# VectorE's gate of batch 2 is put ahead of the last batch's second tile

**Profiler page.** How to read it: one execution, slowest core, us unless ns; L and a number is a source line. 1 busy time by engine, 2 the same in 40 slices (tenths; PEclk the granted TensorE clock), 3 DMA queues, 4 the chain that set the end, 5 groups by cost and what they waited for, 6 DMA issues and landing times.

```text
span 89.3 us, 2077 instructions
## 1 busy us (share of the span) xinstructions
PE 84.8 (95%) x690; PEld 82.6 (93%) x690; DVE 69.6 (78%) x176; ACT 56.8 (64%) x157; POOL 65.8 (74%) x108
## 2 busy tenths in 40 slices
PE   5989999999999999999999999999999999989980
PEld 5957799999999999999999999999999999979970
DVE  0367989679999499889979978497759756899980
ACT  1405346927835879997897694958673849909700
POOL 6450075286999999899989989999988993786700
PEclk9999999999999999999999999999999999999999
DMA  2899998000000000000000000001100020000396
GB/s 27 266 341 389 394 415 341 8 7 0 0 4 0 11 0 0 4 0 0 0 7 0 0 0 0 0 0 73 52 0 0 14 107 7 4 0 0 118 377 210
DMA packets 4188, 7.09 MB, mean 79 GB/s; under 512 B 465, under 2 KB 1873, under 8 KB 4050
## 3 DMA queue, kind: packets, MB, share of 16 engines
q1 hardware_dynamic: 3744, 6.69, 20.9%
q10 hardware_dynamic: 434, 0.28, 1.0%
HBM read 4.87 MB, written 2.10 MB: 78 GB/s over the span
## 4 chain that ended last, share of the span: by engine, by line
PE 82%; POOL 5%; DMA 3%; DVE 3%; ACT 2%; issue 2%; POOLq 0%; ACTq 0%
PE ps_y L369 7%; PE ps_y L382 6%; PE ps_v L299 6%; PE ps_v L303 6%; PE ps_v L301 6%; PE ps_q L303 5%; PE ps_q L299 5%; PE ps_q L301 5%; PE ps_x L238 4%; PE ps_k L289 4%; PE ps_k L292 4%; PE ps_k L290 4%; PE ps_t L339 3%; PE ps_x L351 3%; PE ps_s L395 3%; DMA x_all<-in_x 3%
## 5 line engine op out<-in xcount | busy, mean ns | idle before, releaser
L931 POOL TENSOR_TENSOR rstd<-ve,minus_half 128x2 f32<-128x2 f32 x8 | 5.6, 696 | 8.5 <-ACT nm L783 8.2
L979 POOL TENSOR_TENSOR x_all<-x_all,gob 128x512 f32<-128x512 f32 x8 | 10.2, 1281 | 0.6
L941 POOL TENSOR_SCALAR xhat<-x_all,rstd,nmr 128x256 f32<-128x256 f32 x14 | 8.5, 613 | 2.1 <-PE ps_x L238 1.8
L508 DVE BATCH_NORM_STATS2 st<-x_all 128x6 f32<-128x256 f32 x16 | 5.9, 412 | 3.6 <-DMA x_all<-in_x 3.6
L382 PE MATMUL ps_y<-ctx_bd,eq 128*128 128x136 f32 x64 | 8.7, 279 | 0.0
L520 DVE SCALAR_TENSOR_TENSOR xt_lo<-ps_x,xt_hi 128x512 fp32r<-128x512 f32 x8 | 5.5, 692 | 3.7 <-ACT xt_hi L753 3.7
L968 POOL TENSOR_SCALAR yhat<-y,rstd,nmr 128x256 f32<-128x256 f32 x14 | 7.7, 556 | 0.7
L382 PEld LDWEIGHTS ps_y<-ctx_bd,eq 128*128 128x128 f32 x64 | 8.0, 190 | 0.0
L289 PE MATMUL ps_k<-xt_hi,wk_hi 128*128 128x256 f32 x28 | 7.9, 304 | 0.0
L547 DVE TENSOR_REDUCE qmax<-ps_q 128x32 f32<-128x512 f32 x8 | 5.4, 675 | 3.2 <-PE ps_q L303 3.2
L766 ACT ACTIVATE ek<-ps_k,nkmax 128x256 f32<-128x256 f32 x16 | 7.5, 478 | 0.6 <-DVE nkmax L537 0.6
(11 more groups left out here) (181 smaller groups left out, 288.2 us busy)
## 6 DMA issues: line engine op xcount, KB each, us to landing
out<-x_all SPq DMA_DIRECT2D x7, 256.0 KB, 2.2
x_all<-in_x SPq DMA_DIRECT2D x1, 1024.0 KB, 8.5
gate_bc<-in_cond SPq DMA_DIRECT2D x1, 1024.0 KB, 9.3
x_all<-in_x SPq DMA_DIRECT2D x2, 256.0 KB, 4.0
emb_sb<-in_emb_W SPq DMA_DIRECT2D x1, 512.0 KB, 6.0
x_all<-in_x SPq DMA_DIRECT2D x1, 512.0 KB, 6.1
wk_raw<-in_Wk SPq DMA_DIRECT2D x1, 256.0 KB, 3.2
wv_raw<-in_Wv SPq DMA_DIRECT2D x1, 256.0 KB, 4.8
```

The source lines that it names most:

```text
L508: dve.bn_stats(st1[:, b, t, :], x_all[:, b, t, :]).then_inc(st1_done, 1)
L941: ins = nc.gpsimd.tensor_scalar(xhat[:, t, :], x_all[:, b, t, :], rstd1[:, b, t:t + 1], nmr1[:, b, t:t + 1], ALU.mult, ALU.add)
L979: nc.gpsimd.tensor_tensor(x_all[:, b, :, :], x_all[:, b, :, :], gob[:, :].unsqueeze(1).to_broadcast([P, T, D]), ALU.add).then_inc(xres_don ...
```

**Old kernel.**

| what | value |
|---|---|
| time, median of 3 runs | 90.89 us (90.69 to 91.08) |
| time of the profiled execution | 90.99 us |
| its span | 89.3 us |
| TensorE busy | 84.8 us (95%) |
| VectorE busy | 69.6 us (78%) |
| ScalarE busy | 56.8 us (64%) |
| GpSimd busy | 65.8 us (74%) |
| granted TensorE clock | 1.0 of full speed |

**Computes.**

```python
xn = layer_norm(x, norm_g, norm_b)
q = (xn @ Wq + bq).reshape(B, T, H, dh)
k = (xn @ Wk + bk).reshape(B, T, H, dh)
v = (xn @ Wv + bv).reshape(B, T, H, dh)
q = softmax(q, axis=-1)            # over the 16 features of a head
k = softmax(k, axis=1)             # over the tokens
ctx = einsum('bnhd,bnhl->bhdl', k, v)
y = einsum('bnhd,bhdl->bnhl', q, ctx).reshape(B, T, D)
emb_out = silu(emb) @ emb_W + emb_b            # emb = gate_msa = cond
scale, shift = split(emb_out, 2, axis=-1)
h = layer_norm(y, sn_g, sn_b) * (1.0 + scale) + shift
h = silu(h) @ out_W + out_b
return x + gate_msa * h
```

**Modification.** In VectorE's list the gate of batch 2 (`gate_o(L - 5)`) moves up by two calls: from behind the first tile's `normalise_last` to a place right behind `split_s(L - 2)`, the low part of batch 5. No instruction is added or removed, and no other engine's list changes.

```diff
             variance_y(L - 1)
             scale_y_last(0)
             split_s(L - 2)
+            gate_o(L - 5)
             scale_y_last(1)
             normalise_last(0)
-            gate_o(L - 5)
             normalise_last(1)
             gate_o(L - 4)
             split_s(L - 1)
```

**Forecast.** TensorE was taken to set the time where the change acts, with VectorE's results ready just before use. Base 90.89 plus 0.26 us, from a delay of 0.20 to 0.33, gave 91.15 us, range 90.8 to 91.6.

**Effect.** Change in run time: +0.36%.

| what | before | after |
|---|---|---|
| time, median (lowest to highest) of 22 executions each, taken side by side | 91.06 us (90.67 to 91.31) | 91.38 us (90.95 to 91.76) |
| time of the profiled execution | 90.99 us | 91.72 us |
| its span | 89.3 us | 90.0 us |
| TensorE busy | 84.8 us (95%) | 86.0 us (96%) |
| VectorE busy | 69.6 us (78%) | 69.8 us (78%) |

The ratio is 1.0036, with a 95% interval of 1.0023 to 1.0050: the kernel is 0.33 us slower (0.21 to 0.46). The base of the prediction was the median of three executions, 90.89; the 22 beside the changed kernel gave 91.06.

A forecast was written before the change was run, and what follows sets the result against it.

The forecast's parts named there:

- TensorE bounds the end, and VectorE is only just ahead of it: At the last batches TensorE runs without a gap, 79.78 to 86.60; VectorE's results have 0.50, 0.40 and 0.13 us spare.
- The first wait: TensorE's load for the transposes of the first yhat_l: 81.75 instead of 81.59, 0.16 us late.
- The second wait: VectorE idles for GpSimd's power, s_lo of batch 6 ends 0.33 us late; TensorE goes on at 83.79 at worst, not 83.46.
- The two don't add: On TensorE the delays at yhat_l and s_lo overlap by 0.16 us: 0.20 to 0.33 us late in all.
- The stores may hide some of it: At the end, GpSimd's sum of batch 2 and the train of stores start only 0.15 us later, perhaps hiding some delay.
- strongest slowdown: VectorE's 0.33 us reaches the end in full and the final stores queue for another 0.2 us, giving 91.45 us.
- No way to a gain: No wait in the rows ends sooner by the earlier gate; faster by over 0.5% was given 0.05.

**Why the prediction was right.**

The change makes the kernel 0.33 us slower (0.21 to 0.46) because TensorE, which sets the time at the end, now waits twice for VectorE: its stretch from the transposes of batch 6 to its last matmul is 7.08 us where it was 6.82, and from there to the end of the span it is 2.67 and 2.66 us. It waits for `yhat_l`, the normalised tile of the last batch that it transposes, and for `s_lo` of batch 6, the low part of the operand of that batch's output product. The moved gate no longer fills the time in which VectorE waits for GpSimd (which raises the variance to the power -0.5), so `s_lo`, the later of the two, ends 0.29 us later. The prediction was 0.26 us, 91.15 us on a base of 90.89. A second measurement of 12 executions gave 0.17 us (0.02 to 0.34), with a stretch of 7.11 us.

- **TensorE bounds the end, and VectorE is only just ahead of it.** Right. The prediction read 0.50 us spare at the first `yhat_l`. With the gate cut in two and one half ahead of the second tile (0.33 us) the stretch was 6.86 us and the time that of before (ratio 1.0005, 0.9991 to 1.0020); with two gates (1.20 us) TensorE idled 0.57 us at that place, and the kernel took 0.94 us more. What goes beyond the spare time comes through, what stays below it is free. But the spare time was read too large: TensorE's load starts 0.12 us behind the end of the result even when TensorE is waiting for it, so only 0.38 of the 0.50 us is free. With two gates 1.19 - 0.38 = 0.81 us should come through, and the stretch grew by 0.80.
- **The first wait.** Right in kind, and a little small in size: the prediction had TensorE 0.16 us late, from a hand-over of 0.06 us between the end of `yhat_l` and the weight load. It was 0.12 us (82.10 to 82.22), and TensorE's two steps there took 0.21 us more. With this wait alone (the gate between the second tile's statistics and the first `yhat_l`) the stretch was 7.03 and, in a second run, 7.11 us.
- **The second wait.** Right in kind, with two sizes off that cancel. The prediction had `s_lo` of batch 6 late by 0.33 us, of which up to 0.13 us would be absorbed because TensorE asked for it that much later, and took 0.26 as the middle of 0.20 to 0.33 without working it out. The gate had filled VectorE's wait for GpSimd's power of 0.56 us; moved away, it left 0.22 us of idle time ahead of the second `yhat_l`, and `s_lo` of batch 6 was late by 0.29 us in the frame of before. The 0.13 us were the hand-over and not spare: in the changed kernel TensorE's load came 0.11 us behind `s_lo`. That 0.29 less next to nothing met 0.26 is in part luck. With this wait alone (the gate behind both `yhat_l`) TensorE lost 0.28 us, all at the product of batch 6; with half a gate ahead of the second tile `s_lo` was 0.06 late and TensorE 0.05.
- **The two don't add.** Right: each alone costs 0.21 to 0.29 us, both together 0.26 to 0.29, since a TensorE that is already late for the first reason waits less for the second.
- **The stores may hide some of it.** They did not: it is 2.66 and 2.67 us from TensorE's end to the end of the span. GpSimd's sum of batch 2, which opens the train of stores, started 0.05 us later and not 0.15. The prediction's strongest slowdown, final stores that queue for 0.2 us longer, did not happen either, but one step on it does: with the gate behind both `yhat_l` the train of stores opened 0.5 us nearer to TensorE's end, the last stores took 2.2 us instead of 1.9, the tail grew to 2.93 us, and that kernel took 0.68 us more than before.
- **No way to a gain.** Right. With the gate between the second tile's statistics and the first `yhat_l` the train of stores opened 0.44 us earlier than before, the tail stayed at 2.67 us, and the kernel was slower than before all the same (0.57 us in one measurement and 0.25 in another).
- **A shared memory port, which the prediction leaves out.** The gate now runs from 79.47 to 80.15, while GpSimd writes yhat of batch 6 from 79.06; that took 1.10 us, and 1.09 before, so it was not held up. By the Trainium skill (SBUF — State Buffer, Summary: rules for kernel authors) the one that issues second would be blocked where VectorE has two SBUF inputs and GpSimd reads SBUF. The gate has one input in PSUM and one in SBUF, and the trace agrees in so far as GpSimd wasn't slowed.

What stays open is the noise of the start. The four matmuls on wk_raw took 379 ns each in some executions and 634 in others with the same code, as the granted clock rose to full speed at 4.93 us in one trace and at 7.21 in another, and this lateness lasts to the end. Why it rose when it did, and whether the orders drew their starts by chance alone, isn't shown. The order with the gate between the second tile's statistics and the first `yhat_l` measured 0.57 us over before in 6 executions and 0.25 us in 12.

**What to carry to other kernels.**

An instruction that isn't on the critical path may be filling a wait: look at what its engine does in the gap it leaves (here GpSimd's power, 0.56 us) as well as at what it pushes back. For each result that the bounding engine takes, write down the time between its end and its use; that list (0.50, 0.40 and 0.13 us here) told the stretch of TensorE within 0.1 us for every order tried. Take the hand-over off each of them first (0.11 to 0.12 us here), which leaves 0.38, 0.28 and about nothing. Filling a wait that an engine already has is free, and even half an instruction at the right place can be, as the gate in two tiles showed.

**What the runs showed of the hardware.**

- A wait of TensorE is shown too short, or not at all. Where it lost 0.80 us the trace shows 0.57 us of idle time, where it lost 0.28 the chain of waits shows 0.05, and where it lost 0.21 there is none: only the steps are longer (0.37 for 0.22 us), and the product right behind them as well (0.30 for 0.24 us).
- From the end of VectorE's result to TensorE's weight load, with TensorE waiting, it took 0.11 to 0.12 us (82.10 to 82.22 and 84.06 to 84.17 in the changed kernel, 83.30 to 83.42 with the gate behind both `yhat_l`).
- The start of a run varied by up to 0.8 us between executions (transposes of batch 0 at 6.25 to 7.07 us) and the difference stays to the end. The granted clock was recorded as rising to 2.4 GHz at 4.93 to 7.21 us, and the same four matmuls took 1.03 to 1.91 us. It is larger than the effect that was studied, so two profiled executions are compared over a stretch and not by their spans.
